# A CIN recommendation tower: two of layer 1's three fp32 pairs become split pairs, products in PSUM, low parts by VectorE, out0 single, joined slots

## What was changed

Slot 0 alone stays fp32. Slots 1 to 7 are split pairs. Slots 1, 2, 4, 5 and 7 go through SBUF with low parts by GpSimd as before; slots 1 and 2, and slots 4 and 5, are each multiplied and rounded in one operation of 128x2048. Slots 3 and 6 are multiplied into one PSUM buffer of two banks, zv, from which ScalarE rounds and VectorE takes the low part. Layer 0's last product uses half of the same buffer. To make room in PSUM, out0 has one buffer in place of two. The order of the work on ScalarE and VectorE is changed with it. The MLP's PSUM outputs move to the new buffers.

```diff
-NE = 3
-NS = C1 - NE
+GROUPS = [("exact", [0]), ("pool", [1, 2]), ("vec", [3]), ("pool", [4, 5]), ("vec", [6]), ("pool", [7])]
+GN = len(GROUPS)
+POOL_SLOTS = [j for kind, slots in GROUPS if kind == "pool" for j in slots]
+VEC_SLOTS = [j for kind, slots in GROUPS if kind == "vec" for j in slots]
+POOL_GROUPS = [n for n in range(GN) if GROUPS[n][0] == "pool"]
+VEC_GROUPS = [n for n in range(GN) if GROUPS[n][0] == "vec"]
+GROUPS_OF_HALF = [sum(slots[0] < C1 // 2 for _, slots in GROUPS), GN]
+NP, NV, NG = len(POOL_SLOTS), len(VEC_SLOTS), len(POOL_GROUPS)
+NS = C1 - 1
...
-        z1x = sb("z1x", [P, NE, 2, N])
-        z1 = sb("z1", [P, NS, 2, N])
+        z1x = sb("z1x", [P, 2, N])
+        z1 = sb("z1", [P, NP, 2, N])
...
-        out0 = pb("out0", [P, 2, N])
+        out0 = pb("out0", [P, N])
         out1 = pb("out1", [P, 2, N])
         f0 = pb("f0", [P, N])
         f1 = pb("f1", [P, 2, N])
-        zv4 = pb("zv4", [P, N])
+        zv = pb("zv", [P, 2, N])
+        zv4 = zv[:, 0, :]
         mlp1 = [f1[:, 0, :], f1[:, 1, :], out1[:, 0, :], out1[:, 1, :]]
-        mlp2 = [f0[:, :], zv4[:, :]]
-        mlp3 = out0[0:1, 0, :]
+        mlp2 = [zv[:, 0, :], zv[:, 1, :]]
+        mlp3 = out0[0:1, :]
...
-                base, used = base_of(t), [now(C1 * (t - 2) + n * (half + 1)) for half in range(2)]
+                base, used = base_of(t), [now(GN * (t - 2) + g) for g in GROUPS_OF_HALF]
...
                 def low(k):
-                    pool.wait_ge(hi1_done, NS * (i - LAG) + k + 1)
-                    nc.gpsimd.tensor_tensor(z1_lo[:, k, :, :], z1[:, k, :, :], z1_hi[:, k, :, :].bitcast(F32),
-                                            ALU.subtract).then_inc(lo1_done, 1)
+                    s = POOL_SLOTS[k] - 1
+                    g = [n for n in range(NG) if POOL_SLOTS[k] in GROUPS[POOL_GROUPS[n]][1]][0]
+                    pool.wait_ge(hi_pool_done, NG * (i - LAG) + g + 1)
+                    nc.gpsimd.tensor_tensor(z1_lo[:, s, :, :], z1[:, k, :, :], z1_hi[:, s, :, :].bitcast(F32),
+                                            ALU.subtract).then_inc(lo_pool_done, 1)
 
                 if model >= LAG:
                     low(0)
+                    low(1)
                 if model + UNROLL < TILES:
                     for j in range(GJ):
                         gather(idx_now[:, buf, j:j + 1], buf, j)
                 if model >= LAG:
-                    for k in range(1, NS):
+                    for k in range(2, NP):
                         low(k)
...
-                nc.scalar.activation(hid[:, :], out0[0:H, model % 2, :], ACT.Relu, bias=b0_sb[0:H, :]).then_inc(hid_done, 1)
-
-            def sums0(t, model):
-                for r in range(TB):
-                    done = nc.scalar.activation(junk[H:P, 0, r, :], out0[H:P, model % 2, r * D:(r + 1) * D], ACT.Relu,
+                nc.scalar.activation(hid[:, :], out0[0:H, :], ACT.Relu, bias=b0_sb[0:H, :]).then_inc(hid_done, 1)
+
+            def sums0(t, half):
+                for r in range(half * TB // 2, (half + 1) * TB // 2):
+                    done = nc.scalar.activation(junk[H:P, 0, r, :], out0[H:P, r * D:(r + 1) * D], ACT.Relu,
                                                 bias=b0_sb[H:P, :], accum_out=zA[H:P, bass.ds(t * TB + r, 1)])
-                done.then_inc(sum0_done, 1)
+                if half == 1:
+                    done.then_inc(sum0_done, 1)
 
             def sums1(t, model):
                 act.wait_ge(prod1_done, C1 * t + C1)
@@ -350,39 +364,48 @@
                                                 bias=b1_sb[:, :], accum_out=zB[:, bass.ds(t * TB + r, 1)])
                 done.then_inc(sum1_done, 1)
 
-            def high(t, model, k):
-                act.wait_ge(mult1_done, C1 * t + NE + k + 1)
+            def high(t, model, g):
+                kind, slots = GROUPS[g]
+                a, n = slots[0] - 1, len(slots)
+                act.wait_ge(mult1_done, GN * t + g + 1)
                 if model > 0:
-                    act.wait_ge(prod1_done, C1 * (t - 1) + NE + k + 1)
-                nc.scalar.activation(z1_hi[:, k, :, :], z1[:, k, :, :], ACT.Copy).then_inc(hi1_done, 1)
+                    act.wait_ge(prod1_done, C1 * (t - 1) + slots[-1] + 1)
+                if kind == "pool":
+                    k = POOL_SLOTS.index(slots[0])
+                    nc.scalar.activation(z1_hi[:, a:a + n, :, :], z1[:, k:k + n, :, :], ACT.Copy).then_inc(hi_pool_done, 1)
+                else:
+                    nc.scalar.activation(z1_hi[:, a, :, :], zv[:, :, :], ACT.Copy).then_inc(hi_vec_done, 1)
 
             def body(i, model):
                 t, mt = i - LAG, model - LAG
+                if mt >= 2:
+                    sums1(t - 2, mt - 2)
+                if mt >= 1:
+                    high(t - 1, mt - 1, 5)
+                    high(t - 1, mt - 1, 4)
+                if mt >= 0:
+                    fixed1(t, mt)
                 if 1 <= model <= TILES:
                     hidden(i - 1, model - 1)
+                    sums0(i - 1, 0)
                 if model < TILES:
                     act.wait_ge(mult0_done, 3 * i + 3)
                     if model > 0:
                         act.wait_ge(prod0_done, 3 * i)
-                    nc.scalar.activation(z04[:, :], zv4[:, :], ACT.Copy).then_inc(hi0_done, 1)
+                    nc.scalar.activation(z04[:, :], zv4, ACT.Copy).then_inc(hi0_done, 1)
+                if 1 <= model <= TILES:
+                    sums0(i - 1, 1)
                 if model + 1 < TILES:
                     fixed0(i + 1, model + 1)
                 if mt >= 0:
-                    high(t, mt, 0)
-                if 1 <= model <= TILES:
-                    sums0(i - 1, model - 1)
-                if mt >= 0:
-                    high(t, mt, 1)
-                    high(t, mt, 2)
-                if mt >= 1:
-                    sums1(t - 1, mt - 1)
-                if mt >= 0:
-                    high(t, mt, 3)
-                    high(t, mt, 4)
-                if 0 <= mt + 1 < TILES:
-                    fixed1(t + 1, mt + 1)
+                    for g in range(1, 4):
+                        high(t, mt, g)
 
             steps(act, body)
+            high(TILES - 1, TILES - 1, 5)
+            high(TILES - 1, TILES - 1, 4)
+            sums1(TILES - 2, TILES - 2)
+            act.wait_ge(sum1_done, TILES - 1)
...
+            def low(t, v):
+                dve.wait_ge(hi_vec_done, NV * t + v + 1)
+                a = VEC_SLOTS[v] - 1
+                nc.vector.tensor_tensor(z1_lo[:, a, :, :], zv[:, :, :], z1_hi[:, a, :, :].bitcast(F32),
+                                        ALU.subtract).then_inc(lo_vec_done, 1)
+
+            def mult1(t, mt, g):
+                kind, slots = GROUPS[g]
+                j, n = slots[0], len(slots)
+                if kind == "exact":
+                    dst = z1x[:, :, :].unsqueeze(1)
+                    if mt > 0:
+                        dve.wait_ge(prod1_done, C1 * (t - 1) + j + 1)
+                elif kind == "pool":
+                    k = POOL_SLOTS.index(j)
+                    dst = z1[:, k:k + n, :, :]
+                    if mt > 0:
+                        dve.wait_ge(lo_pool_done, NP * (t - 1) + k + n)
+                else:
+                    dst = zv[:, :, :].unsqueeze(1)
+                nc.vector.tensor_tensor(dst, s1[:, mt % 2, j:j + n, :].unsqueeze(2).broadcast_to([P, n, 2, N]),
+                                        f1[:, :, :].unsqueeze(1).broadcast_to([P, n, 2, N]), ALU.mult).then_inc(mult1_done, 1)
+
             def body(i, model):
+                t, mt = i - LAG, model - LAG
+                buf = model % 2
                 if model < TILES:
-                    buf = model % 2
                     dve.wait_ge(s0_in[buf], landed(i, model, 2, S0S))
                     dve.wait_ge(f0_done, i + 1)
                     for k in range(2):
@@ -440,34 +487,42 @@
                             dve.wait_ge(prod0_done, 3 * (i - 1) + k + 1)
                         nc.vector.tensor_tensor(z0[:, k, :, :], s0[:, buf, 2 * k:2 * k + 2, :],
                                                 f0[:, :].unsqueeze(1).broadcast_to([P, 2, N]), ALU.mult).then_inc(mult0_done, 1)
-                    if model > 0:
+                if mt >= 1:
+                    low(t - 1, 1)
+                if model < TILES:
+                    if mt >= 1:
+                        dve.wait_ge(lo_vec_done, NV * t)
+                    elif model > 0:
                         dve.wait_ge(lo0_done, i)
-                    nc.vector.tensor_tensor(zv4[:, :], s0[:, buf, 4, :], f0[:, :], ALU.mult).then_inc(mult0_done, 1)
+                    nc.vector.tensor_tensor(zv4, s0[:, buf, 4, :], f0[:, :], ALU.mult).then_inc(mult0_done, 1)
 
                 def low0():
                     if model < TILES:
                         dve.wait_ge(hi0_done, i + 1)
```

(98 more changed lines are left out.)

## The computation

```python
def _cin_layer(h, x0, W, b):
    bsz, H, d = h.shape
    M = x0.shape[1]
    z = jnp.einsum('bhd,bmd->bhmd', h, x0).reshape(bsz, H * M, d)
    out = jnp.einsum('bcd,oc->bod', z, W) + b[None, :, None]
    return jax.nn.relu(out)
out0 = _cin_layer(inputs, inputs, W0, b0)          # 128 outputs
half = LAYER_SIZE[0] // 2
next_hidden = out0[:, :half, :]
direct0 = out0[:, half:, :]
direct1 = _cin_layer(next_hidden, inputs, W1, b1)  # from 64 x 32 pairs
result = jnp.concatenate([direct0, direct1], axis=1)
return jnp.sum(result, axis=-1)
...
h = jnp.concatenate([z, dense_ctx], axis=1)
h = jnp.maximum(h @ W_top1 + b_top1, 0.0)
h = jnp.maximum(h @ W_top2 + b_top2, 0.0)
y = h @ W_top3
```

## The kernel as it stood

| what | value |
|---|---|
| time, median of 3 runs | 1079.69 us (1077.93 to 1081.83) |
| time of the profiled execution | 1078.01 us |
| its span | 1076.2 us |
| TensorE matmul (PE) busy | 1042.7 us, 97% |
| VectorE (DVE) busy | 836.5 us, 78% |
| ScalarE (ACT) busy | 806.7 us, 75% |
| GpSimd (POOL) busy | 886.5 us, 82% |
| granted TensorE clock, whole span | 0.997 of full speed |
| chain that ended last, PE's share | 92% |

### One profiled run, no edit

The page is one execution under the profiler, slowest core; times in us unless marked ns, Lnnn a source line. Parts: engine busy times, 40 slices in busy tenths (PEclk is TensorE's granted clock), DMA queues, the critical chain, the costliest instruction groups (busy, mean ns, idle before and its releaser), DMA issues.

```text
span 1076.2 us, 15854 instructions
## 1 busy us (share of the span) xinstructions
PE 1042.7 (97%) x3325; PEld 628.3 (58%) x3325; DVE 836.5 (78%) x813; ACT 806.7 (75%) x2642; POOL 886.5 (82%) x514
## 2 busy tenths in 40 slices
PE   3789999999999999999999999999999999999997
PEld 1355665566566566556656656655665665665563
DVE  3687877787788888878878877887887887788660
ACT  2468777877887787788778778778877877877772
POOL 4199889888988988898898898889889889887871
PEclk9999999999999999999999999999999999999999
DMA  6998888888888888888888888888888888888510
GB/s 195 345 371 293 282 256 287 299 258 271 306 259 267 292 281 264 281 300 253 276 304 265 263 290 284 266 276 302 259 267 304 262 267 290 286 258 275 183 20 0
DMA packets 89425, 283.92 MB, mean 264 GB/s; under 512 B 12401, under 2 KB 29553, under 8 KB 64706
## 3 DMA queue, kind: packets, MB, share of 16 engines
q1 hardware_dynamic: 84498, 279.52, 78.4%
q0 software_dynamic: 4096, 4.20, 1.4%
q10 hardware_dynamic: 816, 0.03, 0.0%
HBM read 241.77 MB, written 8.39 MB: 232 GB/s over the span
## 4 chain that ended last, share of the span: by engine, by line
PE 92%; POOL 2%; ACT 2%; DMA 2%; SPq 1%; DVE 1%; issue 1%; POOLq 0%; DVEq 0%; ACTq 0%
PE out L530 39%; PE out L520 29%; PE out L504 20%; POOL z_lo L290 2%; PE out L510 1%; DMA x<-x_dram 1%; ACT z_hi L357 1%; ACT junk L349 0%; SPq L257 0%; PE f L555 0%; PE zv L555 0%; DMA off<-in_offsets 0%; DMA emb<-in_tables,idx 0%; POOL emb L272 0%; PE out L487 0%
## 5 line engine op out<-in xcount | busy, mean ns | idle before, releaser
L290 POOL TENSOR_TENSOR z_lo<-z,z_hi 128x1024 fp32r<-128x1024 f32 x320 | 753.9, 2385 | 129.7 <-ACT z_hi L357 128.7
L357 ACT ACTIVATE z_hi<-z 128x1024 fp32r<-128x1024 f32 x320 | 326.7, 1069 | 80.9 <-DVE z L465 76.8
L465 DVE TENSOR_TENSOR z<-s,f 128x1024 f32<-128x1024 f32 x320 | 372.9, 1215 | 1.9
L520 PE MATMUL out<-z1x,w1x 128*128 128x512 f32 x768 | 341.8, 595 | 4.1 <-DVE z1x L465 4.1
L465 DVE TENSOR_TENSOR z1x<-s,f 128x1024 f32<-128x1024 f32 x192 | 225.4, 1218 | 114.8 <-ACT f L332 102.3
L530 PE MATMUL out<-z_hi,w_hi 128*128 128x512 f32 x640 | 255.3, 399 | 4.4 <-POOL z_lo L290 4.3
L520 PEld LDWEIGHTS out<-z1x,w1x 128*128 128x128 f32 x768 | 146.4, 191 | 188.5 <-issue 187.1
L530 PE MATMUL out<-z_lo,w_hi 128*128 128x512 f32 x640 | 253.7, 396 | 0.0
L530 PE MATMUL out<-z_hi,w_lo 128*128 128x512 f32 x640 | 253.5, 396 | 0.0
L504 PE MATMUL out<-z,w0x 128*128 128x512 f32 x512 | 232.6, 597 | 4.3 <-DVE z L441 2.8
L441 DVE TENSOR_TENSOR z<-s,f 128x1024 f32<-128x1024 f32 x128 | 154.9, 1219 | 72.4 <-PE out L504 68.9
(11 more groups left out here) (57 smaller groups left out, 300.9 us busy)
## 6 DMA issues: line engine op xcount, KB each, us to landing
s<-x_dram SPq DMA_DIRECT2D x192, 1024.0 KB, 8.6
hid<-hid SPq DMA_DIRECT2D x128, 256.0 KB
x<-x_dram SPq DMA_DIRECT2D x64, 256.0 KB, 4.0
s<-x_dram SPq DMA_DIRECT2D x64, 256.0 KB, 7.2
x_dram<-emb SPq DMA_DIRECT2D x64, 128.0 KB
emb<-in_tables,idx_now POOLq DMA_INDIRECT x120, 6.3
z<-in_L_rec_W SPq DMA_DIRECT2D x1, 1024.0 KB, 6.7
z<-in_L_rec_W SPq DMA_DIRECT2D x1, 512.0 KB, 5.0
```

The costliest lines, as they stand in the source:

```text
L290: nc.gpsimd.tensor_tensor(z1_lo[:, k, :, :], z1[:, k, :, :], z1_hi[:, k, :, :].bitcast(F32), ALU.subtract).then_inc(lo1_done, 1)
L357: nc.scalar.activation(z1_hi[:, k, :, :], z1[:, k, :, :], ACT.Copy).then_inc(hi1_done, 1)
L465: nc.vector.tensor_tensor(dst, s1[:, mt % 2, j, :].unsqueeze(1).broadcast_to([P, 2, N]), f1[:, :, :], ALU.mult).then_inc(mult1_done, 1)
L520: last = nc.tensor.matmul(out1[:, model % 2, :], w1x[:, j, h, :], z1x[:, j, h, :], start=(j == 0 and h == 0), stop=False)
```

## Forecast, written ahead of the run

TensorE bounds the kernel before, at 15.90 us a tile; after, a ScalarE-VectorE loop of 6.4 + 9.6 = 16.0 us does, losing 64 x 0.1 = 6 us on 1079.7. Predicted 1085 us, range 1062 to 1103.

## Measured

The edit hardly moved the run time (+0.49%).

| | before | after |
|---|---|---|
| time, median of 5 runs each | 1077.93 us (1077.5 to 1081.83) | 1084.13 us (1083.32 to 1085.21) |
| ratio, with its 95% interval | | 1.0049 (1.0036 to 1.0061) |
| span of the profiled execution | 1076.2 us | 1082.9 us |
| mean time of a tile, over 60 tiles | 15.82 us | 15.86 us |

The kernel became 0.5% slower. The time of a tile is taken between two of ScalarE's layer 0 results 60 tiles apart: (1023.22 - 74.11) / 60 before, (1025.26 - 73.76) / 60 after.

The account below looks back on a forecast made before the run.

Parts of the forecast that it names:

- The loop: ScalarE's 6.4 us and VectorE's 9.6, in program order, take 16.0 us a tile, 0.1 above 15.90: 6 us lost.
- The joined rounding of 128x2048: ScalarE rounding the product of slots 4 and 5: about 2.0 us, from 2.04 for two single slots.
- VectorE's part: From slot 6's low part through the product of slots 4 and 5: 9.4 us, 9.6 with handovers.
- The tile of before: One of 64 tiles before the change, read as 517.06 - 501.16 = 15.90 us, with TensorE hardly idle.
- TensorE's own need: After the change TensorE alone would need 15.28 us a tile, 40 us less in all; that gain not expected.
- VectorE's own load: VectorE per tile: 13.07 us before, 15.3 with two more low parts and joined slots, about 15.5 with three waits.
- The single buffer of layer 0's output: Single out0 should not bind: its sums end while TensorE still has split passes; no size given.
- GpSimd's five low parts: GpSimd keeps its five low parts a tile; no size given.
- The rival: Shorter joined operations and handovers put the loop below VectorE's 15.5 us, ending near 1054 us; chance of faster 0.32.

Follow-up runs that it names:

- the one with filled gaps: The changed kernel plus 15 useless fp32r matmuls into unused f0, filling TensorE's gaps in layer 1 of the last two tiles: 1083.95 us, ratio 1.004.

## Review

### Why the prediction was right

**What set the time.** Two fp32 pairs as split pairs relieve TensorE: it alone would need about 15.2 us a tile in place of 15.82 (15.82, less 8 passes of 0.43 us, plus 12 of 0.233, is 15.18; an estimate). The measured outcome, 0.5% slower, comes from a loop that passes once a tile through ScalarE and VectorE, in their program order: rounding of slots 4 and 5, eight layer 1 sums, rounding of slots 7 and 6, VectorE's low part of slot 6, then VectorE's products up to slots 4 and 5 of the next tile. It takes 15.86 us, as long as the tile. With four of the eight sums moved out of it, and the same work done, the kernel took 1048.39 us, 0.9719 of the kernel before, 15.27 us a tile, and VectorE worked without a wait. With a useless copy put into it that delays it by 0.53 us, the tile took 16.38 us and the kernel 1116.74, though ScalarE idled 1.29 us a tile. So the order on ScalarE, not the amount of work on any engine, took 0.59 us a tile, about 35 of the 38 us that TensorE's relief of 0.64 us a tile was worth.

**The loop was forecast, and 0.14 us too long.** It was priced at 16.0 us and measured 15.86. The joined rounding of 128x2048 was taken as two single ones, 2.0 us; the sums follow it after 512.84 - 511.02 = 1.82. The sums (2.31 us against 2.32) and the two single roundings with the handover (2.04) were as priced. VectorE's part, from the start of the low part at 517.19 to ScalarE's next start at 526.88, was 9.69 us against 9.6.

**The tile of before was read 0.08 us too long.** One tile was read from one pair of rows as 15.90 us; over 60 tiles it is 15.82. The loss is the difference of the two, so the errors partly cancel in it: it is 0.04 us a tile, 2.4 us in all, where 0.1 and 6 us were forecast. The same reading made TensorE's own need 15.28 us in place of about 15.2.

**The end was not forecast, and it made the number fit.** The drain after the last layer 0 result is 1.6 us longer: in it TensorE waits six times for GpSimd's low parts, 4.5 us in all, where the kernel before waits once, 0.7 us. In the profiled execution the first MLP matmuls also ran at the granted clock of 0.5, and the MLP took 3.0 us longer; whether it did in the other executions is not shown. The forecast 1085 lay 5.3 us above the 1079.69 us known then for the kernel before; the measured 1084.13 lies 6.2 us above the 1077.93 of its five runs. The loop makes 2.4 us of that, so its mechanism was right, and that the number fits so closely is partly luck.

**VectorE's own load** was put at 15.3 us of work and 15.5 with waits for its own results. That was 0.2 too much: with half of the sums moved, VectorE has 15.1 us of work in a tile and gets through it in 15.27, without a wait for another engine. There it sets the tile. The single buffer of layer 0's output did not bind, as forecast: with the change alone the last sums that free it end at 521.86, and the next matmul into it starts at 524.93. GpSimd's five low parts did not set the tile either: GpSimd waits 1.5 us a tile for ScalarE (82.2 us in 55 waits between 100 and 980 us).

**The rival,** that the loop is shorter than priced and the kernel gains, did not come about with this order. Its 1054 us is near the 1048.39 us that the kernel gives once the loop is opened.

### What to carry to other kernels

Before work is moved from the bounding engine to others, it is not enough that each of them stays under the new tile time: walk the loop that their program orders and single buffers close (an operation, all that stands behind it on its engine until the next handover, and so on back to itself) and add it up. Here no engine was full (VectorE, the fullest, was busy 96% of a middle stretch) and the loop cost the whole gain; ScalarE's idle time at one point of the loop did not help at another. The cure here was to move work that nobody waits for soon, like sums of an older tile, from inside the loop into the place where that engine waits. Don't take the chain on the profile's page for the answer: with half of the sums moved it put 92% on TensorE, though VectorE was the one without a wait, and with the extra copy 59% on GpSimd, though GpSimd waited 2 us a tile for ScalarE. And read a period over many tiles, since 0.08 us in one tile is 5 us in 60.

### What the runs showed of the hardware

After TensorE had waited 2.7 us for the last sums, the granted clock was 1.0 in the profiled executions of the kernel before, of the one with half of the sums moved and of the one with filled gaps, and fell to 0.50 and about 0.7 in those of the change alone and of the extra copy. Where it fell to 0.50, the first two records of the MLP took 1063.68 - 1061.84 = 1.84 us from start to start of the next, against 1059.11 - 1058.18 = 0.93 before, and the MLP took 3.0 us more. The Trainium skill ("TensorE: Matmul & The Clock Gate", section "What's actually happening") says that the activity check runs freely and is not tied to the kernel's start, so that the point at which the clock changes differs between runs; the five traces, with the same wait and two outcomes, agree with that but don't prove it.

GpSimd's low part of 128x1024 took 2385 ns with VectorE 78% busy over the span, 2397 ns at 91% and 2404 ns at 93%: VectorE's added work hardly slowed it.
